# A selective scan on VectorE: full-width steps, and a gated product in four pieces

## The edit

The multiply-add and the clip of a step each become one instruction over 512 columns, with one semaphore each (s_pre, s_h) in place of two; the other engines wait on the same counts of the single semaphores. The gated product is issued as four products of 128 columns: between the multiply-add and the clip and behind the clip, in steps 2 and 3. Its waits stand before the first piece and its semaphore is raised by the last.

```diff
-        s_pre = [sem(f"s_pre{e}") for e in range(2)]
-        s_h = [sem(f"s_h{e}") for e in range(2)]
+        s_pre = sem("s_pre")
+        s_h = sem("s_h")
...
         @block.vector
         def _(dve):
-            def scan_pre(i, k, s, e):
-                half = slice(256 * e, 256 * e + 256)
-                if s == 0 and e == 0:
+            def scan_pre(i, k, s):
+                if s == 0:
                     dve.wait_ge(s_ad, num(i, k, 1, 1))
                     dve.wait_ge(s_v0, num(i, k, 1, 1))
                 if s >= 1 or from_chunk(i, k, 1):
-                    dve.wait_ge(s_h[e], num(i, k, T, s))
-                if s >= DIRECT and e == 0:
+                    dve.wait_ge(s_h, num(i, k, T, s))
+                if s >= DIRECT:
                     dve.wait_ge(s_v, num(i, k, COPIED, s - DIRECT + 1))
                 v = pv[s] if s < DIRECT else xv[k % 2][:, s - DIRECT, :]
-                dve.scalar_tensor_tensor(out=pre[:, half], in0=h[:, (s - 1) % 8, half], scalar=ad[k % 2][:, s:s + 1],
-                                         in1=v[:, half], op0=ALU.mult, op1=ALU.add).then_inc(s_pre[e], 1)
-
-            def scan_clip(i, k, s, e):
-                half = slice(256 * e, 256 * e + 256)
-                dve.wait_ge(s_pre[e], num(i, k, T, s + 1))
-                if e == 0 and s % 4 == 0 and (s >= 8 or from_chunk(i, k, 1)):
+                dve.scalar_tensor_tensor(out=pre[:, :], in0=h[:, (s - 1) % 8, :], scalar=ad[k % 2][:, s:s + 1],
+                                         in1=v[:, :], op0=ALU.mult, op1=ALU.add).then_inc(s_pre, 1)
+
+            def scan_clip(i, k, s):
+                dve.wait_ge(s_pre, num(i, k, T, s + 1))
+                if s % 4 == 0 and (s >= 8 or from_chunk(i, k, 1)):
                     dve.wait_ge(s_yg, num(i, k, 4, s // 4 - 1))
-                dve.tensor_scalar(h[:, s % 8, half], pre[:, half], -CLIP, CLIP, ALU.max, ALU.min).then_inc(s_h[e], 1)
-
-            def gated(i, k):
-
-                dve.wait_ge(s_yg, num(i, k, 4, 4))
-                dve.wait_ge(s_sg, num(i, k, 1, 1))
-                if from_chunk(i, k, 1):
-                    dve.wait_ge(s_yt, num(i, k))
-                dve.tensor_tensor(yg[:, :], py[k % 2][:, :], sg[:, :], ALU.mult).then_inc(s_ygs, 1)
+                dve.tensor_scalar(h[:, s % 8, :], pre[:, :], -CLIP, CLIP, ALU.max, ALU.min).then_inc(s_h, 1)
+
+            def gated(i, k, quarter):
+
+                part = slice(128 * quarter, 128 * quarter + 128)
+                if quarter == 0:
+                    dve.wait_ge(s_yg, num(i, k, 4, 4))
+                    dve.wait_ge(s_sg, num(i, k, 1, 1))
+                    if from_chunk(i, k, 1):
+                        dve.wait_ge(s_yt, num(i, k))
+                made = dve.tensor_tensor(yg[:, part], py[k % 2][:, part], sg[:, part], ALU.mult)
+                if quarter == 3:
+                    made.then_inc(s_ygs, 1)
 
             def pair(i, fixed=None):
                 for k in range(2):
                     c = 4 if fixed is None else 2 * fixed + k
                     for s in range(T):
-                        for e in range(2):
-                            scan_pre(i, k, s, e)
-                        for e in range(2):
-                            scan_clip(i, k, s, e)
-                        if s == 2 and c >= 1:
-                            gated(i, k - 1)
+                        scan_pre(i, k, s)
+                        if s in (2, 3) and c >= 1:
+                            gated(i, k - 1, 2 * s - 4)
+                        scan_clip(i, k, s)
+                        if s in (2, 3) and c >= 1:
+                            gated(i, k - 1, 2 * s - 3)
 
 
             dve.memset(h[:, 7, :], 0.0).then_inc(s_zero, 1)
```

More of the change, by code:

```diff
@@ L258, in load_xv @@
                     if from_chunk(i, k, 2):
-                        sp.wait_ge(s_pre[1], read)
+                        sp.wait_ge(s_pre, read)
                     at = 32 * (s % 4) + NB * (s // 4)
@@ L356, in turn_xhat @@
                 if from_chunk(i, k, 1):
-                    pe.wait_ge(s_pre[1], num(i, k, T, 1 - T))
+                    pe.wait_ge(s_pre, num(i, k, T, 1 - T))
                 for m in range(MT):
@@ L374, in token_coef @@
                 if from_chunk(i, k, 1):
-                    pe.wait_ge(s_pre[1], num(i, k, T, 2 - T))
+                    pe.wait_ge(s_pre, num(i, k, T, 2 - T))
                 for m in range(MT):
@@ L397, in step_products @@
                 if from_chunk(i, k, 1):
-                    pe.wait_ge(s_pre[1], num(i, k, T, 4 - T))
+                    pe.wait_ge(s_pre, num(i, k, T, 4 - T))
                 for q in range(DIRECT):
@@ L416, in y_group @@
                     pe.wait_ge(s_cw, num(i, k, 1, 1))
-                pe.wait_ge(s_h[1], num(i, k, T, 4 * r + 4))
+                pe.wait_ge(s_h, num(i, k, T, 4 * r + 4))
                 c_of = cw[k % 2][:, :, :].rearrange("p r n -> p (r n)")
@@ L436, in turn_y @@
                 pe.wait_ge(s_ygs, num(i, k, 1, 1))
-                pe.wait_ge(s_pre[1], num(i, k, T, T + 3))
+                pe.wait_ge(s_pre, num(i, k, T, T + 3))
                 for m in range(MT):
@@ L451, in project_out @@
                 pe.wait_ge(s_yts, num(i, k, 1, 1))
-                pe.wait_ge(s_pre[1], num(i, k, T, T + 4))
+                pe.wait_ge(s_pre, num(i, k, T, T + 4))
                 residual(i, k)
@@ L940, in decay @@
                 if from_chunk(i, k, 2):
-                    pool.wait_ge(s_pre[1], read)
+                    pool.wait_ge(s_pre, read)
                 pool.tensor_scalar(ad[k % 2][:, :], th[:, :], acol[:, 0:1], 1.0, ALU.mult, ALU.add).then_inc(s_ad, 1)
```

## The program it belongs to

```python
def step(h, inputs):
    ad, bd, xt, ct = inputs
    h = jnp.clip(h * ad[:, :, None] + bd[:, :, None] * xt[:, None, :], -10.0, 10.0)
    yt = jnp.einsum('bd,bdh->bh', ct, h)
    return (h, yt)
_, ys = jax.lax.scan(step, h0, (Ad.transpose(1, 0, 2), Bd.transpose(1, 0, 2), xn.transpose(1, 0, 2), Cm.transpose(1, 0, 2)))
y = ys.transpose(1, 0, 2) + D * xn
return y * jax.nn.silu(gate) @ W_out.T
```

## The kernel as it stood

| what | value |
|---|---|
| time, median of 3 runs | 667.5 us (666.28 to 667.88) |
| the profiled execution: its own time, and its span | 667.13 us, 665.4 us |
| VectorE busy | 643.6 us, 97% of the span, 2114 instructions |
| TensorE matmul busy | 626.5 us, 94% |
| ScalarE busy | 544.9 us, 82% |
| GpSimd busy | 126.0 us, 19% |
| granted TensorE clock, mean | 0.997 |
| chain of waits, line 587 (multiply-add) | 50% |
| chain of waits, line 595 (clip) | 25% |
| chain of waits, line 603 (gated product) | 3% |

### Its profile

One profiled execution on the slowest core, in us unless ns is written; L12 is line 12 of the kernel. 1 busy time (PEld: TensorE's weight loads), 2 busy tenths in 40 slices (PEclk: granted clock), 3 DMA queues, 4 the chain that ended last, 5 costly groups with the idle time before them and its releaser, 6 DMA issues.

```text
span 665.4 us, 16647 instructions
## 1 busy us (share of the span) xinstructions
PE 626.5 (94%) x4443; PEld 419.9 (63%) x4443; DVE 643.6 (97%) x2114; ACT 544.9 (82%) x1378; POOL 126.0 (19%) x197
## 2 busy tenths in 40 slices
PE   8889999999999999999999999999999999999767
PEld 5756676666676666667666667666667666666433
DVE  6499999999999999999999999999999999999996
ACT  3689988888988888888888888888898888888751
POOL 0122202212211212211212220221221121222100
PEclk9999999999999999999999999999999999999989
DMA  5387778867778877678976776887667986777880
GB/s 148 92 209 217 202 194 214 212 177 185 182 178 213 214 185 191 177 182 210 213 195 173 189 181 193 213 205 194 182 178 172 216 226 168 195 191 174 191 210 13
DMA packets 75065, 124.04 MB, mean 186 GB/s; under 512 B 8544, under 2 KB 21112, under 8 KB 75016
## 3 DMA queue, kind: packets, MB, share of 16 engines
q1 hardware_dynamic: 75024, 123.62, 73.3%
HBM read 110.97 MB, written 12.58 MB: 186 GB/s over the span
## 4 chain that ended last, share of the span: by engine, by line
DVE 77%; issue 8%; PE 7%; ACT 4%; DMA 3%; SPq 0%; POOL 0%; ACTq 0%; DVEq 0%; POOLq 0%
DVE pre L587 50%; DVE h L595 25%; DVE yg L603 3%; ACT xv L778 2%; DMA xv<-xn_scratch 2%; PE pc L344 1%; DMA xn_scratch<-xn 1%; PE py L518 1%; PE pg L333 1%; PE py L420 1%; ACT zx L747 1%; ACT xn L738 0%; ACT xnT L728 0%; PE pv L369 0%; PE pv L474 0%
## 5 line engine op out<-in xcount | busy, mean ns | idle before, releaser
L587 DVE SCALAR_TENSOR_TENSOR pre<-h,ad,xv 128x256 f32<-128x256 f32 x768 | 335.2, 477 | 0.4 <-ACT xv L778 0.3
L778 ACT ACTIVATE xv<-xv,bc 128x512 f32<-128x512 f32 x384 | 272.7, 749 | 25.2 <-DMA xv<-xn_scratch 25.1
L595 DVE TENSOR_SCALAR h<-pre 128x256 f32<-128x256 f32 x1024 | 249.2, 285 | 0.0
L420 PE MATMUL py<-h,cw 128*32 128x512 f32 x1024 | 136.9, 607 | 11.3 <-DVE h L595 11.2
L344 PEld LDWEIGHTS pc<-diag,xr 128*128 128x128 f32 x1024 | 126.2, 192 | 27.6 <-issue 25.7
L344 PE MATMUL pc<-diag,xr 128*128 128x128 f32 x1024 | 139.5, 280 | 1.4 <-ACT xr L687 1.2
L587 DVE SCALAR_TENSOR_TENSOR pre<-h,ad,pv 128x256 f32<-128x256 f32 x256 | 110.9, 475 | 2.9 <-PE pv L400 2.9
L333 PEld LDWEIGHTS pg<-xt,win 128*128 128x128 f32 x512 | 59.6, 191 | 23.4 <-issue 23.4
L942 POOL TENSOR_SCALAR ad<-th,acol 128x16 f32<-128x16 f32 x32 | 33.0, 1032 | 204.9 <-ACT th L757 166.2
L333 PE MATMUL pg<-xt,win 128*128 128x128 f32 x512 | 65.4, 281 | 0.0
L432 PE MATMUL pg<-win,xtb 128*128 128x512 f32 x128 | 63.5, 618 | 0.0
(11 more groups left out here) (85 smaller groups left out, 702.3 us busy)
## 6 DMA issues: line engine op xcount, KB each, us to landing
xv<-xn_scratch SPq DMA_DIRECT2D x384, 256.0 KB, 4.8
xn_scratch<-xn SPq DMA_DIRECT2D x32, 256.0 KB, 2.0
xt<-in_xT SPq DMA_DIRECT2D x32, 128.0 KB, 4.5
xtb<-in_xT SPq DMA_DIRECT2D x32, 128.0 KB, 5.3
out<-fin SPq DMA_DIRECT2D x32, 128.0 KB, 5.0
win<-in_w_in SPq DMA_DIRECT2D x2, 512.0 KB, 5.2
wout<-in_w_out SPq DMA_DIRECT2D x1, 512.0 KB, 5.8
rows<-in_rows SPq DMA_DIRECT2D x1, 100.0 KB
```

Source lines behind the costliest of these rows:

```text
L420: mm = pe.matmul(py[k % 2][32 * q:32 * q + 32, :], c_of[:, 128 * r + 32 * q:128 * r + 32 * q + 32], h[:, (4 * r + q) % 8, :], start=False, ...
L587: dve.scalar_tensor_tensor(out=pre[:, half], in0=h[:, (s - 1) % 8, half], scalar=ad[k % 2][:, s:s + 1], in1=v[:, half], op0=ALU.mult, op1= ...
L595: dve.tensor_scalar(h[:, s % 8, half], pre[:, half], -CLIP, CLIP, ALU.max, ALU.min).then_inc(s_h[e], 1)
L778: act.activation(xv[j][:, n, :], xv[j][:, n, :], ACT.Copy, scale=bc[j][:, s:s + 1]).then_inc(s_v, 1)
```

## Timing with the edit

The edit cost 2.8% of the run time.

The changed kernel takes 686.0 us (685.28 to 686.37) where the kernel before takes 667.57 us, a ratio of 1.0279 with a 95% interval of 1.0266 to 1.0292. It is slower by 18.4 us; the forecast was 674.5 us, 7 us more than before, and 686.0 lies on the upper end of its range of 666 to 686. The profiled execution has a span of 684.6 us, against 665.4 before.

What follows compares the result with a forecast made beforehand. VectorE was taken to bound the kernel. A chunk of 16 x 1.23 + 0.36 = 20.04 us, 0.17 more, gave +5.4 us over 32 chunks, 673; 1.5 for a second wait made 674.5, range 666 to 686.

Steps and rivals of the forecast that it cites:

- VectorE as the bound, and its chunk time as the measure: Whole kernel: VectorE, busy 97% of the span, sets the time through its 32 chunks of 16 steps.
- A dependence costs 0.11 to 0.12 from start to start: VectorE scan after the change: each instruction waits for the one just before it, costing 0.11 to 0.12 us.
- The changed step taken as 1.23 us: One scan step after: multiply-add 0.74, clip 0.415 and two gaps of 0.035 us, against 1.20 before.
- two gaps of 0.035: Scan step after: about 0.035 us between an instruction's end and its dependent successor's start, twice a step.
- The 16 steps of a chunk before the change taken as 19.87 us: VectorE scan before: 19.87 us from one gated product to the next, used as the chunk time to compare with.
- Four gated pieces add 0.36 us to a chunk: Gated product in the scan: each piece holds VectorE 0.205, covers 0.115 of gap; four add 0.36, against 0.60 before.
- 1.5 us allowed for a second wait: Multiply-add in 12 of 16 steps: also waits for the scaled row, behind the blocking wait; 1.5 us in all.
- The strongest way to the other side: Scan step: recorded half lengths include pipeline time; full-width pair takes 1.19, chunk 19.4, kernel 652 us; chance of faster 0.17.
- +0.17 us for a chunk: VectorE chunk after: 20.04 us against 19.87 before, 0.17 more, +5.4 us over 32 chunks.

## Review

### Why the prediction went the right way and fell short

The change took the kernel from 667.6 to 686.0 us, 18.4 more, where 7 more were forecast. The cause of the slower kernel is that nearly every multiply-add and every clip now stands directly behind the instruction whose result it reads, and VectorE starts an independent instruction 0.12 us earlier than a dependent one. Before, the two halves of the columns took turns, and that time was covered by the other half.

In numbers: a step is one multiply-add and one clip over all 512 columns. At that width without adjacent dependences it took 1.00 us, measured by letting even and odd steps run as two separate recurrences, with the same number and width of instructions. As two halves of 256 columns that take turns it took 1.195. So making one instruction of two saves 0.195 us a step. The changed kernel takes 1.2475: the two exposed dependences cost 0.248 and eat the saving. The reverse test says the same: with the old halves kept and only their order changed, so that two of four instructions followed the one that they read, the kernel took 792.4 us, 124.5 more, or 0.12 for each exposed dependence. Here every dependence is carried by a semaphore; how much of the 0.12 belongs to the write and how much to the semaphore, no run tells apart.

The account of the whole: 512 x 0.052 = 27 us for the steps; the gated product adds 0.29 us to a chunk where it added 0.59, which gives back 9 us; the first step of each chunk is 0.09 longer than the others where it was 0.01 to 0.02 longer, 2.5 us; the scan starts 0.6 us earlier. Together 19.9, and the span grew by 19.2.

Point by point:

- VectorE as the bound, and its chunk time as the measure: right. Of the 37.9 us that VectorE is idle in the scan of the changed kernel, 3.6 are put down to TensorE and none to ScalarE. With the adjacent dependences gone these two did set the pace, at 641.5 us.
- A dependence costs 0.11 to 0.12 from start to start, read from two dependent adds in the prologue: right. It was 0.12 to 0.125 in the scan. The Trainium skill, Perfetto Trace Analysis, "DVE / Act Engine Instruction (TENSOR_ADD, Activation, etc)", has the shape of this: the next instruction may prefetch once the one before has executed, while the semaphore of the one before rises only when its writes are acknowledged. The trace agrees with that order of events: 0.66 us to an independent start, 0.75 to the recorded end, 0.785 to a dependent start.
- The changed step taken as 1.23 us: this is the term that failed most. It was put together from 0.74 for the multiply-add, 0.415 for the clip and two gaps of 0.035 (1.225, rounded up). They measured 0.75, 0.425 and together 0.07, and a step 1.2475. The 0.0175 in between looks small, but 512 steps make 9 us of it. The gaps were right; the two lengths, taken from halves that overlap their neighbours and extended by columns, were each 0.01 short. At full width but overlapping again, in the two separate recurrences, they were 0.747 and 0.421, so more than half of that lies in the extension by columns.
- The 16 steps of a chunk before the change taken as 19.87 us: a misreading. It came from one chunk, which held a single stretch longer by 0.15. Its neighbours take 19.72, and 32 times 0.15 is 4.8 us.
- Four gated pieces add 0.36 us to a chunk: right in kind, too high. They add 0.29, 2 us less in all: a piece holds the engine for 0.20 us, and covers 0.12 to 0.13 of gap where 0.115 was forecast. With the product left in one piece the changed kernel took 692.4 us instead of 686.0, so the split wins 6.4.
- 1.5 us allowed for a second wait, for the scaled row, behind the one that blocks in 12 of 16 steps: wrong place. Steps with two waits are no longer than steps with one (1.25 and 1.24 to 1.25), though the second is an instruction of its own in the queue, of 0.02 us: it passes while the clip still runs. At a chunk's first step there are three waits, the separate instruction takes 0.05 us, and it is that of the blocking wait, which stood last in the program; the step is 0.09 longer. With the blocking wait put first the kernel took 683.3 us, 2.7 less. The forecast had no term for this step.
- The strongest way to the other side, that a full-width step with its gaps takes 1.19 because a recorded length holds time spent behind a neighbour: false. The recorded length grew a little when the overlap with a neighbour was gone (the clip of 256 columns from 0.285 to 0.294), and the step took 1.2475.

Taken together, the forecast had +0.17 us for a chunk and it was +0.62: 0.28 more from the size of a step, 0.15 from the misread chunk of the kernel before, 0.09 from the first step's waits, less 0.07 for the gated pieces. The mechanism was forecast; the small difference of two large terms was mis-sized.

The Trainium skill, VectorE: DVE Perf Modes, "Rules for kernel authors", advises for chained operations to "Minimize op *count*, not sems". By it the change, with 931 fewer instructions on VectorE, would gain. The measurements decide otherwise here: fewer instructions paid 0.195 us a step, and the dependences that now bind neighbours cost 0.248.

### What to carry to other kernels

When two halves of a chain take turns on one engine, merging them saves one fixed cost for each instruction but exposes the time to the result for each dependence; price both from the trace, the first from independent neighbours and the second from dependent ones, and split or merge accordingly. Put short independent work into the gaps that remain, and where an instruction has several waits, put the one that really blocks first (with three, that gave 2.7 us back here; with two, the kernel had it first already). A difference of 0.02 us in a loop body that runs 512 times is 10 us: read its length from many turns of the loop, not from one.

### What the runs showed of the hardware

- The price of an exposed dependence on VectorE hardly depends on the width or the kind of instruction: 0.115 for a multiply-add of 256 columns (0.51 against 0.395 from start to start), 0.12 for one of 512 (0.785 against 0.66), 0.125 for a clip of 512 (0.46 against 0.335), 0.11 for an add of 512 in the prologue (0.71, against 0.60 for the gated product of that width, an instruction of the same kind).
- An instruction that starts on an empty engine is recorded slightly longer than one behind a running neighbour: the clip 0.294 against 0.285 us at 256 columns, and 0.43 against 0.41 to 0.42 at 512 next to a gated piece. The cause of that was not tried.
- Waits beyond the first show as a separate instruction in the queue of VectorE: 0.021 us at the steps with two waits, 0.050 at those with three, one instruction for both. The one of 0.05 costs 0.09 us a chunk where the blocking wait is in it, and nothing that shows where it isn't.
